# A graph-attention kernel on one core: the softmax normalisation of all batches moved from GpSimd to VectorE

## The chip, the core and the metric

The kernel runs on one core of a Trainium2 chip. A core has five engines that run their own instruction streams and wait for one another through semaphores: TensorE (PE: matmuls; PEld is its weight load), VectorE (DVE), ScalarE (ACT), GpSimd (POOL), and SyncE (SP), which here only issues DMAs. The metric is the device time of one execution in microseconds. The kernel before takes 727.28 us (median of three runs, 727.01 to 727.44).

## What is computed

One layer of masked graph attention over 16 batches of 512 nodes with 256 features and 8 heads, then a residual sum and a layer norm. Everything is float32 at the interface.

```python
q = heads(x @ Wq); k = heads(x @ Wk); v = heads(x @ Wv)
scores = jnp.einsum('bhnd,bhmd->bhnm', q, k) / sqrt_dk
scores = jnp.where(mask, scores, -jnp.inf)          # mask from adj
attn = jax.nn.softmax(scores, axis=-1)
out = jnp.einsum('bhnm,bhmd->bhnd', attn, v)
x = _layernorm(x + jax.nn.relu(out.reshape(b, n, d)) @ Wo, axis=-1)
```

## The kernel before

**Tiles.** A batch has 8 heads in two groups g of four, and 512 nodes in four tiles t of 128, so 32 score tiles of 128x512, counted n = g, t, head. PE makes each tile twice. The plain one (`scores`, L490, bank `ps_s`, two banks in turn) exists only for its row maximum: DVE adds the mask and takes the maximum (`maximum`, L751: a custom instruction and a read of its accumulator into `row_max`). The transposed one (`scores_transposed`, L509, bank `ps_st`, three banks) has the maxima of the tile folded in; ACT takes its exponential into `probs_t` (L658). PE then multiplies by the values (`probs_times_v`, L525, bank `ps_pv`).

**Normalisation.** Softmax is divided out at the end. POOL adds the exponentials of the four t of a group into `probs_sum` (`sum_probs`, L888: t = 1, 2 and 3, four instructions each, one per head). PE sums `probs_sum` over its rows (`denominators`, L544), DVE transposes that (`turn`, L789), inverts it (`invert`, L794) and spreads the reciprocals to the shape of the output (`spread`, L801, tile `inv_t`). ACT copies `ps_pv` with the ReLU into `attn_t[g]` (`copy_pv`, L700). Then `attn_t` is multiplied by `inv_t` in place: by POOL in L901 for all batches but the last, by DVE in L807 for the last. PE multiplies by `Wo` (`project_out`, L606). The norm needs one power on POOL (`rstd`, L894), from which DVE makes `shift` (L834).

**Order.** Nothing is scheduled automatically. Every engine runs the same loop of periods, one per batch, of 32 positions each. At position p PE issues the transposed scores of tile p + 8 of batch b, then the plain scores of tile p of batch b + 1; ACT the exponential of tile p + 8; DVE the maximum of tile p of batch b + 1; POOL the sums whose last exponential is tile p + 8. All other jobs are put behind a position by tables of numbers: `EXTRA` for PE, `SCALAR_EXTRA`, `VECTOR_EXTRA`, `GPSIMD_EXTRA`; an entry (17, "attn", 0, 0) reads: behind position 17, job attn, group 0, of this period's batch (-1: the batch before). The names ending in LAST serve the period of the last batch. An engine works its list strictly in order, so an instruction that waits holds all behind it.

**The places in question.** For group 1, `turn`, `invert` and `spread` stand behind positions 0 and 1 of the next period; for group 0, behind positions 17, 17 and 18. Below, s(n) is the plain score matmul of tile n and max(n) the maximum of it. PE's s(n) waits until max(n - 2) has been read out, since there are two banks:

```python
wait(pe, max_done, b.count(TILES, n - 1))
pe.matmul(ps_s[n % 2][:, :], ...)
```

On POOL the sums of group 1 of t = 2 are due behind position 19, directly behind the multiplication at position 17; they wait for the exponential of tile 27 and for the sums of t = 1. On DVE the mask of the batch after next is made (L774) behind positions 12, 21 and 25. The multiplication reads two tiles in SBUF; the mask one, in int32; `shift` two, of four columns.

Of the kernel before, what the change touches and what calls it, by code (L numbers as in the profile page):

```python
# [9 lines left out]
ALU = mybir.AluOpType  # L10
# [59 lines left out]
def place(n):  # L70

    return n // (NT * HG), n // HG % NT, n % HG

def tile_at(b, n):

    return b.plus(n // TILES), n % TILES

def timed(name, b):  # L80

    first, second, steady, last, end = TABLES[name]
    if b.off < 0:
        return first if b.off < -1 else second
    if b.off < B - 1:
        return steady
    return last if b.off == B - 1 else end

def wait(eng, sem, value):  # L90

    if value > 0:
        eng.wait_ge(sem, value)
# [9 lines left out]
def run_periods(eng, period):  # L103

    for b in range(FIRST, LAST + 1):
        period(Batch(b))
# [56 lines left out]

SCALAR_EXTRA_END = [(0, "evac", 1, -1), (9, "rows", 0, -1)]

GPSIMD_EXTRA = [(0, "attn", 1, -1), (10, "rstd", 0, -1), (17, "attn", 0, 0)]

GPSIMD_EXTRA_FIRST = []

GPSIMD_EXTRA_SECOND = []  # L170

GPSIMD_EXTRA_LAST = [(9, "attn", 1, -1), (12, "rstd", 0, -1)]

GPSIMD_EXTRA_END = [(19, "rstd", 0, -1)]

VECTOR_EXTRA = [(0, "turn", 1, -1), (1, "invert", 1, -1), (1, "spread", 1, -1), (2, "x_t", 0, 2), (8, "out", 0, -1),
                (8, "stats", 0, -1), (9, "out", 1, -1), (9, "x_t", 1, 2), (10, "stats", 1, -1), (12, "mask", 0, 2),
                (12, "mask", 1, 2), (13, "mean", 0, -1), (13, "qk", 0, 2), (15, "shift", 0, -1), (15, "qk", 1, 2),
                (17, "turn", 0, 0), (17, "invert", 0, 0), (18, "spread", 0, 0), (21, "mask", 2, 2),
                (25, "mask", 3, 2), (31, "qk", 2, 2), (31, "qk", 3, 2)]  # L180

VECTOR_EXTRA_FIRST = [(2, "x_t", 0, 2), (9, "x_t", 1, 2), (12, "mask", 0, 2), (12, "mask", 1, 2), (13, "qk", 0, 2),
                      (15, "qk", 1, 2), (21, "mask", 2, 2), (25, "mask", 3, 2)]
# [2 lines left out]
                       (12, "mask", 1, 2), (13, "qk", 0, 2), (15, "qk", 1, 2), (21, "mask", 2, 2),  # L186
                       (25, "mask", 3, 2), (31, "qk", 2, 2), (31, "qk", 3, 2)]

VECTOR_EXTRA_LAST = [(-1, "turn", 1, -1), (1, "invert", 1, -1), (1, "spread", 1, -1), (8, "out", 0, -1),
                     (8, "stats", 0, -1), (9, "out", 1, -1), (11, "stats", 1, -1), (16, "turn", 0, 0),  # L190
                     (16, "mean", 0, -1), (18, "shift", 0, -1), (20, "invert", 0, 0), (26, "spread", 0, 0),
                     (26, "attn", 0, 0)]

VECTOR_EXTRA_END = [(-1, "turn", 1, -1), (2, "invert", 1, -1), (7, "spread", 1, -1), (7, "attn", 1, -1),
                    (9, "out", 0, -1), (10, "out", 1, -1), (11, "stats", 0, -1), (12, "stats", 1, -1),
# [4 lines left out]
          "SCALAR_EXTRA": (SCALAR_EXTRA_FIRST, SCALAR_EXTRA_SECOND, SCALAR_EXTRA, SCALAR_EXTRA_LAST, SCALAR_EXTRA_END),  # L200
          "GPSIMD_EXTRA": (GPSIMD_EXTRA_FIRST, GPSIMD_EXTRA_SECOND, GPSIMD_EXTRA, GPSIMD_EXTRA_LAST, GPSIMD_EXTRA_END),
          "VECTOR_EXTRA": (VECTOR_EXTRA_FIRST, VECTOR_EXTRA_SECOND, VECTOR_EXTRA, VECTOR_EXTRA_LAST, VECTOR_EXTRA_END),
          "SYNC_JOBS": (SYNC_JOBS_FIRST, SYNC_JOBS_SECOND, SYNC_JOBS, SYNC_JOBS_LAST, SYNC_JOBS_END)}
# [3 lines left out]
def graph_attention(nc, x, adj, wq, wk, wv, wo, out):  # L207
    with ExitStack() as ctx:
        def sb(name, shape, dt):
            return ctx.enter_context(nc.sbuf_tensor(name, shape, dt))  # L210
# [4 lines left out]
        def sem(name):  # L215
            return ctx.enter_context(nc.semaphore(name))
# [14 lines left out]
        mask = [sb(f"mask{p}", [P, NT, N], BF16) for p in range(2)]  # L231
# [19 lines left out]
        inv_t = sb("inv_t", [P, N], F32)  # L251
        inv_den = sb("inv_den", [P, N // DK], F32)
        attn_t = [sb(f"attn_t{g}", [P, N], F32) for g in range(G)]
        stats = sb("stats", [P, NT, 6], F32)
        mean_var = sb("mean_var", [P, NT, 2], F32)
        var_eps = sb("var_eps", [P, NT], F32)
        rstd = sb("rstd", [P, NT], F32)
        shift = sb("shift", [P, NT], F32)
# [35 lines left out]
        pv_copied = sem("pv_copied")  # L294
# [11 lines left out]
        inv_den_made = sem("inv_den_made")  # L306
        attn_ready = sem("attn_ready")
# [24 lines left out]
        def in_parts(b):  # L332

            return b.off == B - 1

        def slot_of(g, t):
            return (g * NT + t) % SLOTS
# [27 lines left out]
        def sums_alone(b):  # L365

            return b.off == B - 1
# [15 lines left out]
        def wait_short_bank(eng, b, job, part, rel):  # L383

            if own_bank(job, b.plus(rel)):
                return
            period, bank = b, bank_number(job, part)
            while period.off > FIRST:
                in_bank = [(j, p, r) for _, j, p, piece, r in timed("EXTRA", period)
                           if (j, p, r) in SHORT and piece == 0 and bank_number(j, p) == bank  # L390
                           and period.plus(r).exists and not own_bank(j, period.plus(r))]
                if period is b:
                    in_bank = in_bank[:in_bank.index((job, part, rel))]
                if in_bank:
                    job, part, rel = in_bank[-1]
                    s, per = SHORT_READ[job]
                    wait(eng, s, period.plus(rel).count(per, part + 1))
                    return
                period = period.plus(-1)
# [5 lines left out]
        def _(sp):  # L405
# [42 lines left out]
            def store(b, _):  # L448
                wait_apart(sp, normed, b.count(NT, NT), sp_passed)
                sp.dma_start(out_v[b.index], y_of(b)).then_inc(out_stored, 16)  # L450
# [281 lines left out]
        def _(dve):  # L732
# [44 lines left out]
            def seed(b, n):  # L777

                if by_dve(b, n) and seeds_before(n + 1) > seeds_before(n):
                    dve.wait_ge(probs_ready, b.count(TILES, bank_before(n) + 1))  # L780
                    dve.tensor_copy(ps_st[n % ST_BANKS][:, :], mask_t[b.parity][:, place(n)[1], :]).then_inc(late_seeded, 1)
# [66 lines left out]
            def period(b):  # L848
                if b.off == -1:
                    split_weights(2)  # L850
                for pos in range(-1, TILES):
# [3 lines left out]
                    if batch.exists and pos >= 0:  # L855
                        seed(batch, n)
                    for after, job, part, rel in timed("VECTOR_EXTRA", b):
                        if after == pos and b.plus(rel).exists:
# [5 lines left out]
        @block.gpsimd  # L864
        def _(pool):
            for n, idt in enumerate((ident, ident_bf)):
                pool.memset(idt[:, :], 0.0).then_inc(zeroed, 1)
                pool.wait_ge(zeroed, n + 1)
                pool.affine_select(out=idt[:, :], in_=idt[:, :], compare_op=ALU.not_equal, fill=1.0, base=0,
                                   pattern=[[-1, P]], channel_multiplier=1).then_inc(idents_made, 1)  # L870
            for p in range(2):
                pool.wait_ge(idents_made if p == 0 else ones_row_made, 2 - p)
                pool.memset(k_pack[p][ROWS:P, :, :].bitcast(F32), 1.0).then_inc(ones_row_made, 1)
            pool.wait_ge(ones_row_made, 2)
            pool.wait_ge(consts_made, 1)

            def sum_probs(b, g, t):

                if t == 1:
                    wait(pool, den_ready, b.count(2, g - 1))  # L880
                pool.wait_ge(probs_ready, b.count(TILES, HG * (g * NT + t + 1)))
                if t == 1:
                    so_far = probs_t[:, slot_of(g, 0), :, :]
                else:
                    so_far = probs_sum[g][:, :, :]
                    pool.wait_ge(probs_summed, b.count(2 * (NT - 1), (NT - 1) * g + t - 1))
                for i in range(HG):
                    ins = pool.tensor_tensor(probs_sum[g][:, i, :], so_far[:, i, :], probs_t[:, slot_of(g, t), i, :],  # L888
                                             ALU.add)
                ins.then_inc(probs_summed, 1)  # L890

            def reciprocal_std(b, _):
                pool.wait_ge(var_eps_made, b.count(1, 1))
                pool.tensor_tensor(rstd[:, :], var_eps[:, :], minus_half[:, :], ALU.pow).then_inc(rstd_made, 1)  # L894

            def normalise(b, g):
                if in_parts(b):
                    return
                pool.wait_ge(pv_copied, b.count(2, g + 1))
                pool.wait_ge(inv_den_made, b.count(2, g + 1))  # L900
                pool.tensor_tensor(attn_t[g][:, :], attn_t[g][:, :], inv_t[:, :], ALU.mult).then_inc(attn_ready, 1)  # L901

            jobs = {"rstd": reciprocal_std, "attn": normalise}

            def period(b):
                for pos in range(-1, TILES):
                    batch, n = tile_at(b, pos + LEAD)
                    g, t, i = place(n)
                    if batch.exists and i == HG - 1 and t > 0 and pos >= 0 and not sums_alone(batch):
                        sum_probs(batch, g, t)  # L910
                    for after, job, part, rel in timed("GPSIMD_EXTRA", b):
                        if after == pos and b.plus(rel).exists:
                            jobs[job](b.plus(rel), part)

            run_periods(pool, period)
# [19 lines left out]
```

## Time and profile before

| | before |
|---|---|
| median of 3 runs | 727.28 us |
| profiled execution: time, span | 728.76 us, 727.0 us |
| busy in the span: PE, DVE, ACT, POOL | 692.6, 579.4, 588.2, 517.7 us |
| one period of one batch | about 42.5 us |
| multiplications by the reciprocals | 30 on POOL (1284 ns each), 2 on DVE (692 ns each) |

The profile records one execution. Its span runs from the first to the last instruction; the time includes what lies around it. In rows of instructions the first number is the start in us from the span's start, the second the duration in us; in square brackets stands how long the engine was idle before it and what ended that.
### The profile page before, as it was taken

The page shows a single profiled execution, that of the slowest core. Times are in us where ns is not written, and L with a number is a line of the kernel's source. Part 1 is how long each engine was busy: PE and PEld are TensorE (multiplying, and loading weights), DVE is VectorE, ACT ScalarE, POOL GpSimd, SP SyncE. Part 2 cuts the span into 40 slices and gives each one's busy share as a digit, 9 for nine tenths or more (in the row PEclk, how much of TensorE's full clock was granted, in tenths as well). Part 3 has the DMA queues.
Part 4 walks back from the last instruction along what each step waited for, and adds up shares of the span by engine and source line. Part 5 has one row for each costly group of instructions (what it writes and reads, how often), then busy time and mean ns, then how long its engine had stood idle before and what let it go on. Part 6 is the DMA issues. An engine that isn't in the chain of part 4 may idle for free.

```text
span 727.0 us, 12502 instructions
## 1 busy us (share of the span) xinstructions
PE 692.6 (95%) x3636; PEld 406.6 (56%) x3696; DVE 579.4 (80%) x1498; ACT 588.2 (81%) x1137; POOL 517.7 (71%) x416
## 2 busy tenths in 40 slices
PE   7799999999999999999999999999999999999994
PEld 6455556556655655665565566556555655645442
DVE  4678788788888978887897888889788888978664
ACT  3149888979798897979889797988979798898852
POOL 4008887878788687878878787886878788788600
PEclk9669999999999999999999999999999999999998
DMA  8777664666658466675855566684566758545101
GB/s 239 159 167 126 138 167 111 171 119 163 150 124 210 111 172 118 169 147 123 215 112 168 117 159 157 121 214 111 168 119 163 151 124 215 110 119 81 59 30 58
DMA packets 98947, 102.80 MB, mean 141 GB/s; under 512 B 40000, under 2 KB 66112, under 8 KB 98880
## 3 DMA queue, kind: packets, MB, share of 16 engines
q1 hardware_dynamic: 97792, 100.95, 59.6%
q10 hardware_dynamic: 1088, 1.05, 0.4%
q8 instruction: 30, 0.49, 0.3%
q14 instruction: 37, 0.30, 0.2%
HBM read 34.60 MB, written 8.39 MB: 59 GB/s over the span
## 4 chain that ended last, share of the span: by engine, by line
PE 80%; DVE 7%; ACT 5%; issue 5%; DMA 1%; SPq 0%; POOLq 0%; POOL 0%; DVEq 0%; ACTq 0%
PE ps_st L509 17%; PE ps_s L490 17%; PE ps_pv L525 16%; PE ps_short L565 9%; PE ps_short L606 7%; PE ps_short L578 6%; DVE ps_s L751 5%; PE ps_short L544 4%; ACT probs_t L658 2%; PE ps_short L554 2%; PE ps_st L513 2%; ACT ps_st L668 1%; DVE lo_q L765 1%; PE ps_short L585 1%; DMA k_pack<-lo_k 1%
## 5 line engine op out<-in xcount | busy, mean ns | idle before, releaser
L751 DVE CUSTOM_DVE_ANT_0 ps_s<-ps_s,mask 128x512 f32<-128x512 f32 x512 | 352.0, 698 | 106.5 <-PE ps_s L490 102.2
L658 ACT ACTIVATE probs_t<-ps_st 128x512 f32<-128x512 f32 x512 | 303.6, 600 | 85.2 <-PE ps_st L509 77.9
L888 POOL TENSOR_TENSOR probs_sum<-probs_sum,probs_t 128x512 f32<-128x512 f32 x240 | 305.8, 1305 | 12.4 <-ACT probs_t L658 8.0
L490 PE MATMUL ps_s<-k_pack,q_pack 96*128 96x512 f32 x512 | 232.2, 455 | 11.0 <-DVE row_max L751 8.9
L509 PE MATMUL ps_st<-q_pack,k_pack 97*128 97x512 f32 x512 | 224.2, 441 | 2.9 <-ACT ps_st L668 2.5
L668 ACT CAST ps_st<-mask_t 128x512 f32<-128x512 bf16 x368 | 219.8, 597 | 2.4 <-ACT probs_t L658 0.4
L888 POOL TENSOR_TENSOR probs_sum<-probs_t 128x512 f32<-128x512 f32 x120 | 150.1, 1280 | 91.1 <-ACT probs_t L658 91.1
L509 PEld LDWEIGHTS ps_st<-q_pack,k_pack 97*128 97x128 f32 x512 | 96.9, 190 | 103.7 <-issue 46.6
L525 PE MATMUL ps_pv<-probs_t,v_sb 128*32 128x512 f32 x1024 | 130.1, 601 | 1.1 <-ACT attn_t L700 1.1
L490 PEld LDWEIGHTS ps_s<-k_pack,q_pack 96*128 96x128 f32 x512 | 100.7, 197 | 34.7 <-DVE row_max L751 21.2
L894 POOL TENSOR_TENSOR rstd<-var_eps,minus_half 128x4 f32<-128x4 f32 x16 | 16.3, 1018 | 79.0 <-DVE var_eps L830 79.0
L751 DVE DVE_READ_ACCUMULATOR2_ANT row_max<- 128x1 f32 x512 | 71.5, 140 | 0.0
L606 PE MATMUL ps_short<-w_o,attn_t 128*128 128x256 f32 x248 | 61.4, 379 | 0.8 <-DVE attn_t L807 0.8
L901 POOL TENSOR_TENSOR attn_t<-attn_t,inv_t 128x512 f32<-128x512 f32 x30 | 38.5, 1284 | 21.0 <-DVE inv_t L801 21.0
L525 PEld LDWEIGHTS ps_pv<-probs_t,v_sb 128*32 128x32 f32 x1024 | 23.7, 108 | 51.0 <-issue 46.5
L606 PEld LDWEIGHTS ps_short<-w_o,attn_t 128*128 128x128 f32 x248 | 46.8, 189 | 8.9 <-DVE attn_t L807 1.2
L774 DVE TENSOR_SCALAR mask<-adj_in 128x512 bf16<-128x512 int32 x64 | 43.9, 709 | 0.0
L544 PE MATMUL ps_short<-probs_sum,ones 128*32 128x512 f32 x240 | 32.5, 614 | 5.0 <-DVE lo_q L765 5.0
L578 PE MATMUL ps_short<-w_hi_v,x_hi 128*128 128x256 f32 x128 | 36.2, 283 | 1.0 <-DVE x_lo L759 1.0
L578 PE MATMUL ps_short<-w_lo_v,x_hi 128*128 128x256 f32 x128 | 36.1, 282 | 0.0
L578 PE MATMUL ps_short<-w_hi_v,x_lo 128*128 128x256 f32 x128 | 36.0, 282 | 0.0
L707 ACT ACTIVATE y<-y,shift,rstd 128x256 f32<-128x256 f32 x60 | 34.4, 600 | 0.0
(106 smaller groups left out, 733.7 us busy)
## 6 DMA issues: line engine op xcount, KB each, us to landing
adj_in<-in_adj SPq DMA_DIRECT2D x32, 512.0 KB, 4.3
q_pack<-hi_q SPq DMA_DIRECT2D x64, 256.0 KB, 4.1
k_pack<-hi_k SPq DMA_DIRECT2D x64, 256.0 KB, 5.5
q_pack<-lo_q SPq DMA_DIRECT2D x32, 256.0 KB, 3.7
k_pack<-lo_k SPq DMA_DIRECT2D x32, 256.0 KB, 5.9
x_in<-in_x SPq DMA_DIRECT2D x30, 256.0 KB, 3.1
y<-in_x SPq DMA_DIRECT2D x15, 512.0 KB, 3.9
out<-y SPq DMA_DIRECT2D x15, 512.0 KB, 3.4
```

What stands on the lines that cost most here:

```text
L490: pe.matmul(ps_s[n % 2][:, :], q_pack[b.parity][0:ROWS, g * HG + i, t * P:(t + 1) * P], k_pack[b.parity][0:ROWS, g * HG + i, :], start=Tru ...
L509: mm = pe.matmul(bank[:, :], k_pack[b.parity][0:ROWS + 1, g * HG + i, t * P:(t + 1) * P], q_pack[b.parity][0:ROWS + 1, g * HG + i, :], sta ...
L525: mm = pe.matmul(ps_pv[i * DK:(i + 1) * DK, :], v_sb[b.parity][:, t, h * DK:(h + 1) * DK], probs_t[:, slot_of(g, t), i, :], start=(t == 0) ...
L544: mm = pe.matmul(bank[i * DK:(i + 1) * DK, :], ones[:, :], probs_sum[g][:, i, :], start=True, stop=True)
L565: mm = pe.matmul(bank[:, :], w[n][:, k, cols], xt[b.parity][:, k, :], start=(k == 0 and i == 0), stop=(k == KT - 1 and i == 2))
L578: mm = pe.matmul(bank[:, i * D:(i + 1) * D], xt[b.parity][:, k, at], w["v"][:, k, :], start=(k == 0 and p == 0), stop=(k == KT - 1 and p = ...
L606: mm = pe.matmul(bank[:, i * D:(i + 1) * D], attn_t[g][:, t * P:(t + 1) * P], w_o[:, g, :], start=(g == 0), stop=(g == G - 1), skip_group_ ...
L658: act.activation(probs_t[:, slot_of(g, t), i, :], ps_st[n % ST_BANKS][:, :], ACT.Exp, scale=SCALE).then_inc(probs_ready, 1)
L668: act.copy(ps_st[n % ST_BANKS][:, :], mask_t[b.parity][:, place(n)[1], :]).then_inc(mask_seeded, 1)
L751: dve.tensor_tensor_reduce(ps_s[n % 2][:, :], ps_s[n % 2][:, :], mask[b.parity][:, t, :], 1.0, -3.0e38, ALU.add, ALU.max, row_max[b.parity ...
L774: dve.tensor_scalar(mask[b.parity][:, t, :], adj_in[:, t % 2, :], 0, MASKED, ALU.is_equal, ALU.mult).then_inc(mask_made, 1)
L888: ins = pool.tensor_tensor(probs_sum[g][:, i, :], so_far[:, i, :], probs_t[:, slot_of(g, t), i, :], ALU.add)
```

## The change

The multiplication is taken off POOL in all batches and put on DVE, as the next job behind `spread`: behind position 1 for group 1 of the batch before, behind position 18 for group 0. In the last batch's period, group 1 of the batch before moves from position 9 of POOL to position 1 of DVE. The function on DVE (`normalise`, L807) was there for the last batch; POOL's goes away. POOL keeps the sums and the power.

```diff
-GPSIMD_EXTRA = [(0, "attn", 1, -1), (10, "rstd", 0, -1), (17, "attn", 0, 0)]
+GPSIMD_EXTRA = [(10, "rstd", 0, -1)]
...
-GPSIMD_EXTRA_LAST = [(9, "attn", 1, -1), (12, "rstd", 0, -1)]
+GPSIMD_EXTRA_LAST = [(12, "rstd", 0, -1)]
...
-VECTOR_EXTRA = [(0, "turn", 1, -1), (1, "invert", 1, -1), (1, "spread", 1, -1), (2, "x_t", 0, 2), (8, "out", 0, -1),
...
+VECTOR_EXTRA = [(0, "turn", 1, -1), (1, "invert", 1, -1), (1, "spread", 1, -1), (1, "attn", 1, -1), (2, "x_t", 0, 2),
...
-            def normalise(b, g):
-                if in_parts(b):
-                    return
-                pool.wait_ge(pv_copied, b.count(2, g + 1))
-                pool.wait_ge(inv_den_made, b.count(2, g + 1))
-                pool.tensor_tensor(attn_t[g][:, :], attn_t[g][:, :], inv_t[:, :], ALU.mult).then_inc(attn_ready, 1)
-
-            jobs = {"rstd": reciprocal_std, "attn": normalise}
+            jobs = {"rstd": reciprocal_std}
```

The order on DVE around position 18 of a period, before (L751 ISA is a maximum and its read-out):

```order
L794 RECIPROCAL inv_den<-den_t 128x16 [waits den_turned]
L751 ISA ps_s,row_max<-ps_s,mask 128x512 [waits scores_ready]
L751 ISA row_max 128x1
L801 STREAM_TRANSPOSE inv_t<-inv_den 128x512 [waits den_inverted,attn_ready]
L751 ISA ps_s,row_max<-ps_s,mask 128x512 [waits scores_ready]
L751 ISA row_max 128x1
```

and now:

```order
L794 RECIPROCAL inv_den<-den_t 128x16 [waits den_turned]
L751 ISA ps_s,row_max<-ps_s,mask 128x512 [waits scores_ready]
L751 ISA row_max 128x1
L801 STREAM_TRANSPOSE inv_t<-inv_den 128x512 [waits den_inverted,attn_ready]
L807 TENSOR_TENSOR attn_t<-attn_t,inv_t 128x512 [waits inv_den_made,pv_copied]
L751 ISA ps_s,row_max<-ps_s,mask 128x512 [waits scores_ready]
L751 ISA row_max 128x1
```

The multiplication now stands ahead of max(19). The order on POOL around the same place, before (each first instruction of four carries the waits):

```order
L888 TENSOR_TENSOR probs_sum<-probs_t 128x512 [waits probs_ready]
L888 TENSOR_TENSOR probs_sum<-probs_t 128x512 x3
L901 TENSOR_TENSOR attn_t<-attn_t,inv_t 128x512 [waits inv_den_made,pv_copied]
L888 TENSOR_TENSOR probs_sum<-probs_sum,probs_t 128x512 [waits probs_summed,probs_ready]
L888 TENSOR_TENSOR probs_sum<-probs_sum,probs_t 128x512 x3
```

and now:

```order
L888 TENSOR_TENSOR probs_sum<-probs_t 128x512 [waits probs_ready]
L888 TENSOR_TENSOR probs_sum<-probs_t 128x512 x3
L888 TENSOR_TENSOR probs_sum<-probs_sum,probs_t 128x512 [waits probs_summed,probs_ready]
L888 TENSOR_TENSOR probs_sum<-probs_sum,probs_t 128x512 x3
L888 TENSOR_TENSOR probs_sum<-probs_sum,probs_t 128x512 [waits probs_summed,probs_ready]
```

POOL no longer waits for `inv_t` between the sums of t = 1 and t = 2.

## Rows read from the trace of the kernel before

**Rows 1.** The page, part 1: busy us (share of the span) xinstructions
```profile
PE 692.6 (95%) x3636; PEld 406.6 (56%) x3696; DVE 579.4 (80%) x1498; ACT 588.2 (81%) x1137; POOL 517.7 (71%) x416
```

**Rows 2.** The page, part 4: the chain that ended last, shares by engine
```profile
PE 80%; DVE 7%; ACT 5%; issue 5%; DMA 1%; SPq 0%; POOLq 0%; POOL 0%; DVEq 0%; ACTq 0%
```

**Rows 3.** Groups by line and shape: busy us, mean ns, idle before it
```profile
L901 POOL TENSOR_TENSOR attn_t<-attn_t,inv_t 128x512 f32<-128x512 f32 x30 | 38.5, 1284 | 21.0 <-DVE inv_t L801 21.0
L807 DVE TENSOR_TENSOR attn_t<-attn_t,inv_t 128x512 f32<-128x512 f32 x2 | 1.4, 692 | 0.2
```

**Rows 4.** One line each, shift and mask: duration ns min/median/max
```profile
L834 DVE SCALAR_TENSOR_TENSOR shift<-mean_var,rstd x16: 157/1129/1130, 117.0 to 722.3; 128x4 f32<-128x4 f32 x16
L774 DVE TENSOR_SCALAR mask<-adj_in x64: 407/424/1567, 8.5 to 639.3; 128x512 bf16<-128x512 int32 x64
```

**Rows 5.** Instructions in order of time, DVE's shift and mask beside POOL's sums
```profile
370.94 1.28 POOL L888 TENSOR_TENSOR probs_sum<-probs_t 128x512 f32<-128x512 f32 x1 [0.85 <-ACT probs_t L658]
...
371.11 1.13 DVE L834 SCALAR_TENSOR_TENSOR shift<-mean_var,rstd 128x4 f32<-128x4 f32 x1
...
384.81 1.28 POOL L888 TENSOR_TENSOR probs_sum<-probs_sum,probs_t 128x512 f32<-128x512 f32 x1
...
384.83 1.55 DVE L774 TENSOR_SCALAR mask<-adj_in 128x512 bf16<-128x512 int32 x1
...
386.06 1.45 POOL L888 TENSOR_TENSOR probs_sum<-probs_sum,probs_t 128x512 f32<-128x512 f32 x1
```

**Rows 6.** Instructions in order of time around position 18, four engines
```profile
376.11 0.70 DVE L801 STREAM_TRANSPOSE inv_t<-inv_den 128x512 f32<-128x512 f32 x1
376.74 0.67 DVE L751 CUSTOM_DVE_ANT_0 ps_s<-ps_s,mask 128x512 f32<-128x512 f32 x1
377.33 0.13 DVE L751 DVE_READ_ACCUMULATOR2_ANT row_max<- 128x1 f32 x1
377.33 0.72 DVE L751 CUSTOM_DVE_ANT_0 ps_s<-ps_s,mask 128x512 f32<-128x512 f32 x1
377.97 0.14 DVE L751 DVE_READ_ACCUMULATOR2_ANT row_max<- 128x1 f32 x1
...
376.12 0.60 ACT L658 ACTIVATE probs_t<-ps_st 128x512 f32<-128x512 f32 x1
...
376.96 1.29 POOL L901 TENSOR_TENSOR attn_t<-attn_t,inv_t 128x512 f32<-128x512 f32 x1 [1.01 <-DVE inv_t L801]
...
377.77 0.40 PE L490 MATMUL ps_s<-k_pack,q_pack 96*128 96x512 f32 x1
...
378.29 0.59 PE L490 MATMUL ps_s<-k_pack,q_pack 96*128 96x512 f32 x1
```

**Rows 7.** Instructions in order of time, an exponential and the sum it releases; the last multiplication
```profile
397.15 0.60 ACT L658 ACTIVATE probs_t<-ps_st 128x512 f32<-128x512 f32 x1
...
397.82 4.98 POOL L888 TENSOR_TENSOR probs_sum<-probs_sum,probs_t 128x512 f32<-128x512 f32 x4 [0.58 <-ACT probs_t L658]
...
714.73 0.71 DVE L801 STREAM_TRANSPOSE inv_t<-inv_den 128x512 f32<-128x512 f32 x1
715.55 0.69 DVE L807 TENSOR_TENSOR attn_t<-attn_t,inv_t 128x512 f32<-128x512 f32 x1
```

**Rows 8.** Instructions in order of time, s(28) and the maximum ahead of it
```profile
386.91 0.13 DVE L751 DVE_READ_ACCUMULATOR2_ANT row_max<- 128x1 f32 x1
...
387.10 0.50 PE L490 MATMUL ps_s<-k_pack,q_pack 96*128 96x512 f32 x1 [0.46 <-DVE row_max L751]
```

**Rows 9.** Instructions in order of time around position 1, DVE, POOL and PE
```profile
394.71 0.71 DVE L801 STREAM_TRANSPOSE inv_t<-inv_den 128x512 f32<-128x512 f32 x1
395.87 0.70 DVE L751 CUSTOM_DVE_ANT_0 ps_s<-ps_s,mask 128x512 f32<-128x512 f32 x1 [0.45 <-PE ps_s L490]
...
394.72 1.28 POOL L888 TENSOR_TENSOR probs_sum<-probs_t 128x512 f32<-128x512 f32 x1
...
397.41 0.39 PE L490 MATMUL ps_s<-k_pack,q_pack 96*128 96x512 f32 x1
```

More of the change, by code:

```diff
@@ L164 @@
 SCALAR_EXTRA_END = [(0, "evac", 1, -1), (9, "rows", 0, -1)]
-GPSIMD_EXTRA = [(0, "attn", 1, -1), (10, "rstd", 0, -1), (17, "attn", 0, 0)]
+GPSIMD_EXTRA = [(10, "rstd", 0, -1)]
 GPSIMD_EXTRA_FIRST = []
 GPSIMD_EXTRA_SECOND = []
-GPSIMD_EXTRA_LAST = [(9, "attn", 1, -1), (12, "rstd", 0, -1)]
+GPSIMD_EXTRA_LAST = [(12, "rstd", 0, -1)]
 GPSIMD_EXTRA_END = [(19, "rstd", 0, -1)]
-VECTOR_EXTRA = [(0, "turn", 1, -1), (1, "invert", 1, -1), (1, "spread", 1, -1), (2, "x_t", 0, 2), (8, "out", 0, -1),
[L177 to L180, printed above, removed]
+VECTOR_EXTRA = [(0, "turn", 1, -1), (1, "invert", 1, -1), (1, "spread", 1, -1), (1, "attn", 1, -1), (2, "x_t", 0, 2),
+                (8, "out", 0, -1), (8, "stats", 0, -1), (9, "out", 1, -1), (9, "x_t", 1, 2), (10, "stats", 1, -1),
+                (12, "mask", 0, 2), (12, "mask", 1, 2), (13, "mean", 0, -1), (13, "qk", 0, 2), (15, "shift", 0, -1),
+                (15, "qk", 1, 2), (17, "turn", 0, 0), (17, "invert", 0, 0), (18, "spread", 0, 0), (18, "attn", 0, 0),
+                (21, "mask", 2, 2), (25, "mask", 3, 2), (31, "qk", 2, 2), (31, "qk", 3, 2)]
 VECTOR_EXTRA_FIRST = [(2, "x_t", 0, 2), (9, "x_t", 1, 2), (12, "mask", 0, 2), (12, "mask", 1, 2), (13, "qk", 0, 2),
@@ L187 @@
                        (25, "mask", 3, 2), (31, "qk", 2, 2), (31, "qk", 3, 2)]
[L189 to L192, printed above, removed]
+VECTOR_EXTRA_LAST = [(-1, "turn", 1, -1), (1, "invert", 1, -1), (1, "spread", 1, -1), (1, "attn", 1, -1),
+                     (8, "out", 0, -1), (8, "stats", 0, -1), (9, "out", 1, -1), (11, "stats", 1, -1),
+                     (16, "turn", 0, 0), (16, "mean", 0, -1), (18, "shift", 0, -1), (20, "invert", 0, 0),
+                     (26, "spread", 0, 0), (26, "attn", 0, 0)]
 VECTOR_EXTRA_END = [(-1, "turn", 1, -1), (2, "invert", 1, -1), (7, "spread", 1, -1), (7, "attn", 1, -1),
```

## The prediction, made before the changed kernel was run

> **What bounds the kernel now.** First the busy times: PE is busy in 95% of the span, DVE in 80%, ACT in 81%, POOL in 71% [rows 1]. Then the chain of work that ended last: 80% of it is PE, 7% DVE, 5% ACT, and POOL has no share that shows [rows 2]. So time is won or lost only where PE stands still, and POOL's relief of 30 multiplications of 1284 ns [rows 3] is worth nothing by itself. The question is what the same multiplication does on DVE: PE's plain scores s(n) wait for the maximum max(n-2), so whatever stands ahead of a maximum on DVE can stop PE. I therefore read, in order of time, one steady period (359.5 to 402 us) at the two places where the multiplication now stands, on DVE, POOL, ACT and PE together.
>
> **The parts with one answer.** POOL loses 30 instructions; PE, ACT and SP keep theirs in the same order. No DMA is issued or moved by it. `project_out` gets its input no later than now, since in the period read DVE would be done before POOL's 1.29 us were over at position 1, and at position 18 the output projection is half a period away. ACT's copy that the multiplication waits for was done by then at both places, as POOL's multiplication shows: it waited for `inv_t` alone [rows 3]. DVE gets 30 instructions of 692 ns, a price taken from the last batch [rows 3], where POOL adds nothing.
>
> **What the price is while POOL adds.** The trace has no multiplication on DVE beside a running POOL sum. Its nearest relatives are `shift`, which also reads two SBUF tiles, and the mask. `shift` has four columns and takes 157 ns at best, but 1129 ns at the median [rows 4]. One of them: POOL's sum runs from 370.94 to 372.22, `shift` is issued at 371.11 and ends at 372.24, 0.02 us behind it [rows 5]. The mask takes 0.42 us at the median and up to 1.57 [rows 4]; one is issued at 384.83, just behind the start of a sum that ends at 386.09, and ends at 386.38, 0.29 behind it [rows 5]. So such an instruction on DVE waits until the running POOL instruction is over, and one only; it then ends about 0.14 us earlier behind that than it takes alone (0.16 - 0.02, 0.42 - 0.29). POOL's next sum is stretched in turn (1.45 instead of 1.28 us, [rows 5]). The ends of the price are 0.69 us (no wait) and 1.28 + 0.55 = 1.83 us (a whole sum); which it is depends on the moment.
>
> The Trainium skill states a rule that speaks against this change ("SBUF — State Buffer", section "SBUF: two separate sides"): a DVE operation in a two-port mode, or with two SBUF inputs, and a GpSimd operation that reads SBUF exclude each other for the whole instruction, and whichever starts first keeps the ports. By that rule the sum below comes to about 25 us, without it to about 10. The trace agrees on `shift` and the mask; no row shows it for this multiplication.
>
> **Position 18, group 0.** Now: `spread` starts at 376.11 and max(19) at 376.74, max(20) at 377.33; their read-outs end at 377.46 and 378.11. PE starts s(21) at 377.77 and s(22) at 378.29 [rows 6]. From the end of a read-out to the PE start that it releases are 0.06 us (386.91 + 0.13 to 387.10, [rows 8]). So PE has 0.25 us to spare at s(21) and 0.12 at s(22).
> Who comes first? On DVE a multiplication follows `spread` by 0.82 us from start to start [rows 7], so it would be issued at 376.93. POOL, freed of its own multiplication (which it began at 376.96 after 1.01 us of idling, [rows 6]), goes straight to the sums of t = 2; these wait for the exponential that ends at 376.12 + 0.60 = 376.72 [rows 6], and follow such an end by 0.07 us [rows 7]: 376.79. POOL wins by 0.14 us. Both sides hang on PE's matmuls of the same position, so I expect the same winner in every batch.
> Then the first sum runs to 376.79 + 1.28 = 378.07, the multiplication ends at 378.07 + 0.55 = 378.62, and max(19) starts 0.08 earlier, as max(19) now does behind `spread`: 378.54, which is 1.80 us late. Its read-out ends 0.72 us after its start, s(21) follows 0.06 later: 379.32, late by 1.55. max(20) starts 0.59 after max(19) and is read out 0.78 after that: 379.91, s(22) at 379.97 instead of 378.29, late by 1.68. Behind max(19) and max(20) DVE is back in step, because it has idle time that waits for PE. PE has nothing to catch up with; it is simply 1.68 us late.
> This happens in the periods of batches 0 to 14: 15 x 1.68 = 25.2 us. If DVE came first, or did not wait: the multiplication runs 376.93 to 377.62, max(19) starts at 377.54 (0.80 late), s(22) at 377.54 + 0.59 + 0.78 + 0.06 = 378.97, late by 0.68, so 15 x 0.68 = 10.2 us. I take the first, because the nearest rows, `shift` and the mask, wait.
>
> **Position 1, group 1.** `spread` starts at 394.71, so the multiplication is issued at 395.53; the running sum ends at 394.72 + 1.28 = 396.00 [rows 9], the multiplication at 396.55, and max(2) starts at 396.47 instead of 395.87, where DVE now waits 0.45 us for PE [rows 9]. It is read out 0.78 later, and s(4) could start at 397.31; it starts at 397.41 now [rows 9]. Cost nothing, with 0.1 us of cover left. If the sum began later, the wait would be up to 0.8 us longer (1.28 instead of 0.47) and about 0.7 us per batch would come through, 15 x 0.7 = 10.5 us. In the last batch's period POOL adds nothing, so there it costs at most its own 0.69 us [rows 3]; I take 0.
>
> **What comes back.** The mask at position 25 holds PE's s(28) up by 0.46 us, because it waits for nearly a whole sum (1.55 us, [rows 5, 8]). Relative to PE the sums move: their second one is stretched by the multiplication, their last four begin when the later exponential is there, and I place the mask some 0.25 us deeper into a sum than now. It can give back between nothing and 0.46 us in each of 14 batches with such a mask (0 to 6.4 us); the mask already passes unhindered in a few batches, where it could lose the same. I take 2 us.
>
> **Sum.** 25.2 - 2 = 23 us on a span of 727.0 (728.76 us for the whole profiled execution). The timed runs have 727.28 as median, 1.5 below the profiled one; I add the difference to the median: about 750 us. From the bounds of the mask and the last batch the forecast's own range is 727.3 + 25.2 - 6.4 to 727.3 + 25.2 + 1, so 746 to 754.
>
> **Rivals.**
> Own length only: DVE gets in ahead of the sum at position 18, or a multiplication does not wait for POOL as `shift` does. For it: POOL leads by only 0.14 us. Against it: that gap hangs on one position of PE. 727.3 + 10.2 = 737.5 us.
> Faster: POOL is the one that matters; its sums come 1.4 us earlier, the mask at position 25 meets a gap between two sums, and DVE's idle time takes the multiplication. It gives up to 14 x 0.46 = 6.4 us: 721 to 725. It decides for itself only if max(19) and max(20) are late by less than the 0.12 us that PE has to spare; even without any wait they would be late by 0.80. The Trainium skill's rule on this side ("GPSIMD Engine Reference", section "Engine selection") sends elementwise work on a tile to VectorE, since GpSimd is about twice as slow with two inputs; the rows agree on the lengths (1284 and 692 ns) but say nothing of who waits.
> No difference: the lateness at position 18 is taken back by stalls that PE has anyway further on. Against it: the only stall of size there is the 0.46 us at s(28). 726 to 729 us.
> More: position 1 pays as well, as worked out above, 750 + 10 = 760 us; this would also be the place of a multiplication that loses to two sums in a row, which no row shows.
>
> **How the numbers follow.** Forecast 0.72, own length only 0.13, faster 0.03, no difference 0.04, more 0.08. A measurement of this kernel can tell about 0.2% (1.5 us) from no change. Slower by more: 0.72 + 0.13 + 0.08 = 0.93; the same 0.04; faster 0.03. The forecast alone holds less than 8 in 10, so the range goes down to the own-length case, 737, and up to 755.
>
> **What would show it.** In the profile after: L807 32 times, with 0.69 us in the last batch, about 1.7 us at position 18 and 1.0 at position 1, each ending 0.55 us behind the end of a sum; s(21) idle for about 1.5 us on DVE's `row_max`, 15 times; a period of some 44 us; `shift` unchanged. If L807 shows 0.69 us at position 18, the wait or the race was wrong; if it shows 1.7 and PE's idle time before L490 does not grow by some 20 us, PE's dependence was; if PE's granted clock falls behind the new stall, the time is above the range for a reason that this sum leaves out.

## The result: 752.17 us, slower by 3.3%, and where the time stands in the profile after

| | before | after |
|---|---|---|
| median | 727.22 us (727.01 to 727.44) | 752.17 us (750.87 to 752.30) |
| ratio, 95% interval | 1 | 1.0327 (1.0300 to 1.0355) |
| profiled execution: time, span | 728.76, 727.0 us | 752.12, 750.3 us |
| one period, ten of the thirteen steady ones | about 42.47 us | about 44.0 us |

The forecast was 750 us in a range of 737 to 755. The median before is that of four runs here, of three in the table above. The time of an execution goes with its mean granted clock (1 is 2.4 GHz): of thirteen more runs of the kernel before, the five at 0.985 and 0.986 took 726.1 to 726.7 us and the two at 0.978 and 0.979 took 729.3 and 729.4, and the two profiled executions had 0.979 (before) and 0.981 (after). The page after, part 1 (busy us, share of the span, instructions), and of part 4 the shares of the chain that ended last:

```profile
PE 695.7 (93%) x3696; PEld 405.9 (54%) x3696; DVE 616.5 (82%) x1528; ACT 589.7 (79%) x1137; POOL 484.2 (65%) x386
...
PE 75%; DVE 12%; issue 9%; ACT 2%; DMA 1%; SPq 0%; DVEq 0%; POOLq 0%; POOL 0%; ACTq 0%
```

Against [rows 1, 2]: POOL is 33.5 us less busy, DVE 37.1 us more, and PE's busy time has hardly moved while the span grew by 23.3. The relief and the load are nearly equal; the time comes from PE standing still (the waits that follow). On the chain PE falls from 80% to 75%, DVE rises from 7% to 12% and "issue" from 5% to 9%. "issue" is time for which no releaser shows, and here it is a wait, as the chain below shows.

The waits by who waited for whom (us in total, times, longest), first before, then after:

```profile
PE ps_s L490 <- DVE row_max L751: 8.9, 19, 0.8
```

```profile
PE ps_s L490 <- DVE row_max L751: 30.0, 40, 1.4
```

So 21.1 of the 23.3 us stand at the plain scores, behind DVE's maximum. Added up by tile over the rows of L490 in both traces, s(21) idles 21.3 us in 15 times, where no wait showed before, and s(28), behind the mask, 3.9 us in 14 times, where it had 5.0 in 11. The multiplication is dearer on DVE than it was on POOL. First its group (busy us, mean ns, idle before it), then its line with duration ns min/median/max, after:

```profile
L807 DVE TENSOR_TENSOR attn_t<-attn_t,inv_t 128x512 f32<-128x512 f32 x32 | 41.5, 1298 | 3.9 <-DVE inv_t L801 0.5
```

```profile
L807 DVE TENSOR_TENSOR attn_t<-attn_t,inv_t x32: 692/1044/1708, 80.1 to 738.9; 128x512 f32<-128x512 f32 x32
```

POOL took 1284 ns [rows 3]; DVE takes 1298 on average, for an instruction that alone takes 692. The place, in order of time (start us, us), position 18 of the period that answers to [rows 6], DVE, POOL, ACT and PE after:

```profile
386.83 0.71 DVE L801 STREAM_TRANSPOSE inv_t<-inv_den 128x512 f32<-128x512 f32 x1
386.83 0.60 ACT L658 ACTIVATE probs_t<-ps_st 128x512 f32<-128x512 f32 x1
...
387.51 1.29 POOL L888 TENSOR_TENSOR probs_sum<-probs_sum,probs_t 128x512 f32<-128x512 f32 x1 [0.84 <-ACT probs_t L658]
...
387.65 1.70 DVE L807 TENSOR_TENSOR attn_t<-attn_t,inv_t 128x512 f32<-128x512 f32 x1
...
388.76 1.71 POOL L888 TENSOR_TENSOR probs_sum<-probs_sum,probs_t 128x512 f32<-128x512 f32 x1
...
389.27 0.69 DVE L751 CUSTOM_DVE_ANT_0 ps_s<-ps_s,mask 128x512 f32<-128x512 f32 x1
...
390.07 0.51 PE L490 MATMUL ps_s<-k_pack,q_pack 96*128 96x512 f32 x1 [1.42 <-DVE row_max L751]
...
390.72 0.57 PE L490 MATMUL ps_s<-k_pack,q_pack 96*128 96x512 f32 x1
```

POOL's sum starts 0.14 us ahead of the multiplication and ends at 388.80. The multiplication ends at 389.35, 0.55 behind it. max(19) starts 0.08 before that end, and PE's s(21) has stood idle for 1.42 us when it starts. POOL's next sum, which starts while DVE's instruction is under way, takes 1.71 instead of 1.28 us. The chain that ended last, at the same place (start us, us, what):

```profile
387.65 0.06 DVE attn_t L807
387.71 0.21 issue
387.92 0.02 DVEq L100
387.94 1.33 issue
389.27 0.69 DVE ps_s L751
389.96 0.07 DVE row_max L751
```

No semaphore stands for the wait on POOL, so the chain can't name POOL. It files the time under "issue", and the waits name `row_max`, an innocent instruction behind the one that was held. Only the duration of L807, set beside POOL's rows, points at the cause.

A steady period before, then one after (length, then the busy time of PE, PEld, DVE, ACT and POOL, the granted clock, DMA share, GB/s):

```profile
359.50:402.00 42.50, 41.66 (x224) 24.77 (x227) 35.70 (x92) 37.30 (x73) 33.96 (x28) 1.00 0.65 150
```

```profile
370.20:414.20 44.00, 41.94 (x228) 24.72 (x227) 37.90 (x94) 37.29 (x73) 31.72 (x26) 1.00 0.60 145
```

A period has 1.5 us more than before, PE's busy time 0.3 more, and the granted clock stays at its full level, 2.4 GHz, in spite of the new stall.

### The profile page after: what moved, and what is told of

It is laid out like the page before. It is cut to its first block, busy times and chain, and to the rows that moved or that the text cites. A ratio compares the mean times of both kernels' runs of the same rounds, so it can differ in the third digit from the quotient of the medians.

```text
span 750.3 us, 12562 instructions
## 1 busy us (share of the span) xinstructions
PE 695.7 (93%) x3696; PEld 405.9 (54%) x3696; DVE 616.5 (82%) x1528; ACT 589.7 (79%) x1137; POOL 484.2 (65%) x386
## 4 chain that ended last, share of the span: by engine, by line
PE 75%; DVE 12%; issue 9%; ACT 2%; DMA 1%; SPq 0%; DVEq 0%; POOLq 0%; POOL 0%; ACTq 0%
PE ps_pv L525 16%; PE ps_st L509 15%; PE ps_s L490 15%; PE ps_short L565 9%; DVE ps_s L751 7%; PE ps_short L606 7%; PE ps_short L544 4%; PE ps_st L513 3%; PE ps_short L578 3%; PE ps_short L554 2%; DVE lo_q L765 1%; DVE inv_t L801 1%; DVE row_max L751 1%; PE ps_short L585 1%; DMA k_pack<-lo_k 1%
## 5 line engine op out<-in xcount | busy, mean ns | idle before, releaser
L751 DVE CUSTOM_DVE_ANT_0 ps_s<-ps_s,mask 128x512 f32<-128x512 f32 x512 | 352.1, 699 | 96.4 <-PE ps_s L490 91.4
L888 POOL TENSOR_TENSOR probs_sum<-probs_sum,probs_t 128x512 f32<-128x512 f32 x240 | 309.6, 1321 | 42.3 <-ACT probs_t L658 38.2
L490 PE MATMUL ps_s<-k_pack,q_pack 96*128 96x512 f32 x512 | 232.3, 455 | 31.6 <-DVE row_max L751 30.0
L490 PEld LDWEIGHTS ps_s<-k_pack,q_pack 96*128 96x128 f32 x512 | 99.8, 195 | 61.7 <-DVE row_max L751 46.9
L525 PE MATMUL ps_pv<-probs_t,v_sb 128*32 128x512 f32 x1024 | 130.1, 601 | 0.0
L751 DVE DVE_READ_ACCUMULATOR2_ANT row_max<- 128x1 f32 x512 | 71.7, 140 | 0.0
L525 PEld LDWEIGHTS ps_pv<-probs_t,v_sb 128*32 128x32 f32 x1024 | 23.7, 108 | 49.9 <-issue 42.7
L513 PE MATMUL ps_st<-mask_t,ident_bf 128*128 128x512 bf16 x128 | 50.6, 395 | 0.0
L807 DVE TENSOR_TENSOR attn_t<-attn_t,inv_t 128x512 f32<-128x512 f32 x32 | 41.5, 1298 | 3.9 <-DVE inv_t L801 0.5
L774 DVE TENSOR_SCALAR mask<-adj_in 128x512 bf16<-128x512 int32 x64 | 42.3, 683 | 0.0
```

The lines of the kernel that those rows point to most:

```text
L490: pe.matmul(ps_s[n % 2][:, :], q_pack[b.parity][0:ROWS, g * HG + i, t * P:(t + 1) * P], k_pack[b.parity][0:ROWS, g * HG + i, :], start=Tru ...
L513: mm = pe.matmul(bank[:, :], ident_bf[:, :], mask_t[b.parity][:, t, :], start=False, stop=True, skip_group_check=True)
L525: mm = pe.matmul(ps_pv[i * DK:(i + 1) * DK, :], v_sb[b.parity][:, t, h * DK:(h + 1) * DK], probs_t[:, slot_of(g, t), i, :], start=(t == 0) ...
L751: dve.tensor_tensor_reduce(ps_s[n % 2][:, :], ps_s[n % 2][:, :], mask[b.parity][:, t, :], 1.0, -3.0e38, ALU.add, ALU.max, row_max[b.parity ...
```

## The experiments

The theory: DVE's multiplication with two tiles in SBUF waits until the POOL sum that is running is over. At position 18 the sum is always just ahead, the whole delay comes through at PE, and at position 1 it is hidden. The rivals: it is only the multiplication's own length (0.69 us ahead of a maximum); it is the length of the sum that it competes with, shared in proportion to size; position 1 pays as well; POOL's freed time has a price or a gain of its own.

**Only group 1 on DVE** (position 1; group 0 stays on POOL), an edit to the kernel before:

```diff
-GPSIMD_EXTRA = [(0, "attn", 1, -1), (10, "rstd", 0, -1), (17, "attn", 0, 0)]
+GPSIMD_EXTRA = [(10, "rstd", 0, -1), (17, "attn", 0, 0)]
...
-VECTOR_EXTRA = [(0, "turn", 1, -1), (1, "invert", 1, -1), (1, "spread", 1, -1), (2, "x_t", 0, 2), (8, "out", 0, -1),
+VECTOR_EXTRA = [(0, "turn", 1, -1), (1, "invert", 1, -1), (1, "spread", 1, -1), (1, "attn", 1, -1), (2, "x_t", 0, 2), (8, "out", 0, -1),
...
```

> Only the multiplication of group 1 (behind position 1) goes to VectorE; that of group 0 stays on GpSimd behind position 17. Theory (the loss is made at position 18): L807 takes about 1.0 us there, because it is issued in the middle of a sum, max(2) is late by 0.6 us, which idle time covers: 726 to 729 us. Rival (each of the two places costs about half of the 25 us, since the same instruction stands in front of a maximum at both): 738 to 741 us.

Measured: 727.76 us beside 727.59, ratio 1.0011 (0.9988 to 1.0034). Its line of the multiplication (duration ns min/median/max) and its waits at L490:

```profile
L807 DVE TENSOR_TENSOR attn_t<-attn_t,inv_t x17: 691/1036/1047, 98.4 to 715.6; 128x512 f32<-128x512 f32 x17
```

```profile
PE ps_s L490 <- DVE row_max L751: 10.0, 23, 0.8
```

The multiplication waits for a sum here too (1.04 us at the median, of which 0.35 are wait), and it costs nothing that can be measured. That position 1 pays 10 us, as the rival had it, is out.

**Only group 0 on DVE** (position 18; group 1 stays on POOL), an edit to the kernel before:

```diff
-GPSIMD_EXTRA = [(0, "attn", 1, -1), (10, "rstd", 0, -1), (17, "attn", 0, 0)]
+GPSIMD_EXTRA = [(0, "attn", 1, -1), (10, "rstd", 0, -1)]
...
-                (17, "turn", 0, 0), (17, "invert", 0, 0), (18, "spread", 0, 0), (21, "mask", 2, 2),
+                (17, "turn", 0, 0), (17, "invert", 0, 0), (18, "spread", 0, 0), (18, "attn", 0, 0), (21, "mask", 2, 2),
```

> Only the multiplication of group 0 (behind position 18) goes to VectorE; that of group 1 stays on GpSimd. Theory: the whole loss, 749 to 753 us, with L807 at about 1.7 us in 14 or 15 batches and PE idle before L490 by some 20 us more than before. Rival (half at each place): 738 to 741 us.

Measured: 752.24 us beside 727.59, ratio 1.0341 (1.0313 to 1.0369). The same two rows:

```profile
L807 DVE TENSOR_TENSOR attn_t<-attn_t,inv_t x17: 692/1699/1708, 79.9 to 738.6; 128x512 f32<-128x512 f32 x17
```

```profile
PE ps_s L490 <- DVE row_max L751: 29.5, 40, 1.4
```

The whole loss is at position 18: 24.65 us with one half of the change, 24.95 with both.

**DVE first at position 18.** The changed kernel, with POOL's sums of group 1, t = 2, waiting until the multiplication of group 0 is done. Nothing on DVE changes but who comes first:

```diff
+                if g == 1 and t == 2:
+                    pool.wait_ge(attn_ready, b.count(2, 1))
                 pool.wait_ge(probs_ready, b.count(TILES, HG * (g * NT + t + 1)))
```

> The changed kernel with one more wait on GpSimd: the sums of group 1, t = 2, start only when the multiplication of group 0 is done. So the multiplication meets no running sum at position 18. Theory (it waits for the sum that got in 0.14 us earlier): L807 takes 0.69 us there, s(22) is late by 0.68 instead of 1.7 us, 15 x 1.0 = 15 us come back: 735 to 738 us. Rival (the loss is the length of the work put in front of max(19), whatever GpSimd does): 750 to 753 us, as the sums only come later.

Measured: 735.33 us beside 727.59, ratio 1.0106 (1.0073 to 1.0138). Position 18 in order of time (POOL's sums are L890 in this kernel):

```profile
380.04 0.70 DVE L801 STREAM_TRANSPOSE inv_t<-inv_den 128x512 f32<-128x512 f32 x1
...
380.86 0.69 DVE L807 TENSOR_TENSOR attn_t<-attn_t,inv_t 128x512 f32<-128x512 f32 x1
...
381.63 1.27 POOL L890 TENSOR_TENSOR probs_sum<-probs_sum,probs_t 128x512 f32<-128x512 f32 x1 [1.75 <-DVE attn_t L807]
...
382.27 0.50 PE L490 MATMUL ps_s<-k_pack,q_pack 96*128 96x512 f32 x1 [0.41 <-DVE row_max L751]
...
382.92 0.54 PE L490 MATMUL ps_s<-k_pack,q_pack 96*128 96x512 f32 x1
```

With POOL quiet the same instruction in the same place takes 0.69 us, and s(21) idles 0.41 instead of 1.42. So 16.8 us of the 25 go. Not all of that is the multiplication's wait: s(21)'s idle time falls from 21.3 to 6.5 us, and s(28)'s, which is the mask's doing, from 3.9 us to 1.5 (3 times). s(22) starts 2.88 us behind `spread`, 0.70 later than before; the prediction's rival "own length only" had 0.68 for it, 10.2 us in all, and 737.5 us for the time. It came out 2 us lower, which fits the mask (the mean of its line, L774, is 572 ns there, 709 before).

**32 columns.** The changed kernel, with the multiplication cut to a sixteenth; 480 of 512 columns are left undivided:

```diff
-                dve.tensor_tensor(attn_t[g][:, :], attn_t[g][:, :], inv_t[:, :], ALU.mult).then_inc(attn_ready, 1)
+                dve.tensor_tensor(attn_t[g][:, 0:DK], attn_t[g][:, 0:DK], inv_t[:, 0:DK], ALU.mult).then_inc(attn_ready, 1)
```

> The changed kernel with the multiplication cut to 32 of its 512 columns, in all batches (the other 480 columns of each attn_t stay undivided by the softmax denominators). Theory (it waits for the whole running sum whatever its own size): alone about 0.2 us, at position 18 still 1.1 to 1.2 us, ending within 0.1 us of the end of a sum; s(22) late by 1.68 - 0.5 = 1.2 us, 15 x 1.2 = 18 less 2 us: 741 to 746 us. Rival (the loss goes with the length of the instruction): 0.2 us, s(22) late by about 0.2 us: 728 to 731 us.

Measured: 744.91 us beside 727.50, ratio 1.0223 (1.0197 to 1.0249). Its line, and position 18 in order of time:

```profile
L807 DVE TENSOR_TENSOR attn_t<-attn_t,inv_t x32: 192/536/1204, 80.7 to 732.5; 128x32 f32<-128x32 f32 x32
```

```profile
341.38 1.29 POOL L888 TENSOR_TENSOR probs_sum<-probs_sum,probs_t 128x512 f32<-128x512 f32 x1 [0.84 <-ACT probs_t L658]
...
341.52 1.20 DVE L807 TENSOR_TENSOR attn_t<-attn_t,inv_t 128x32 f32<-128x32 f32 x1
...
342.64 0.69 DVE L751 CUSTOM_DVE_ANT_0 ps_s<-ps_s,mask 128x512 f32<-128x512 f32 x1
```

An instruction of 0.19 us takes 1.20, and ends at 342.72, 0.05 behind the end of the sum (342.67). With a sixteenth of the work, 17.4 of 25 us are still there. So DVE's instruction waits until the whole instruction of POOL is over, whatever its own size; the two do not share in proportion to size.

**One input.** The changed kernel, with the multiplication replaced by DVE's block transpose of `attn_t` in place, which has nearly the same length and one SBUF input; the division is left out:

```diff
-                dve.tensor_tensor(attn_t[g][:, :], attn_t[g][:, :], inv_t[:, :], ALU.mult).then_inc(attn_ready, 1)
+                dve.transpose(attn_t[g][:, :], attn_t[g][:, :]).then_inc(attn_ready, 1)
```

> The changed kernel with the multiplication by the reciprocals replaced, in all batches, by a 32x32 block transpose of attn_t in place: an instruction of the same shape and about the same length (0.71 us) with one SBUF input. This leaves the division by the softmax denominators out of the computation. GpSimd is untouched. Theory (two SBUF inputs are what waits for a running sum; the spread itself, of this kind, takes 0.71 us always): 0.71 us at position 18 although a sum is running, 735 to 738 us. Rival (any VectorE instruction at this moment waits, or its place alone costs the time): 1.7 us and 750 to 753 us.

Measured: 733.37 us beside 727.59, ratio 1.0082 (1.0056 to 1.0108). Its line, and position 18 in order of time:

```profile
L807 DVE STREAM_TRANSPOSE attn_t<-attn_t x32: 710/711/714, 78.8 to 719.9; 128x512 f32<-128x512 f32 x32
```

```profile
379.03 1.30 POOL L888 TENSOR_TENSOR probs_sum<-probs_sum,probs_t 128x512 f32<-128x512 f32 x1 [0.84 <-ACT probs_t L658]
...
379.17 0.71 DVE L807 STREAM_TRANSPOSE attn_t<-attn_t 128x512 f32<-128x512 f32 x1
...
380.57 0.50 PE L490 MATMUL ps_s<-k_pack,q_pack 96*128 96x512 f32 x1 [0.41 <-DVE row_max L751]
```

POOL's sum is again 0.14 us ahead, and the transpose runs beside it in its 0.71 us. So it did all 29 times that a sum was running; three of the 32 met none. That POOL is busy, or the place in the order, is thus not enough. The time is a little below the expectation (735 to 738 us); s(28) idles once here (0.4 us), where it did 11 times before.

A transpose is another operation than a multiplication, so the number of inputs is not the only thing that this run changes. The same operation with one input in SBUF is in every kernel: `add_residual` (L816) adds a bank of TensorE's results (`ps_short`) to a tile in SBUF. Its line, and one of them with POOL's sum, in the trace after:

```profile
L816 DVE TENSOR_TENSOR y<-ps_short,y x30: 679/686/691, 107.1 to 722.5; 128x512 f32<-128x512 f32 x30
```

```profile
373.67 1.29 POOL L888 TENSOR_TENSOR probs_sum<-probs_sum,probs_t 128x512 f32<-128x512 f32 x1
...
373.70 0.69 DVE L816 TENSOR_TENSOR y<-ps_short,y 128x512 f32<-128x512 f32 x1
```

It is issued 0.03 us behind the start of a sum, ends while the sum runs, and neither is longer than usual. Of two instructions of one operation and size, the one with two tiles in SBUF waits and the one with one does not.

**The multiplication behind position 24**, between two masks, where DVE waits for PE; otherwise the changed kernel:

```diff
-                (15, "qk", 1, 2), (17, "turn", 0, 0), (17, "invert", 0, 0), (18, "spread", 0, 0), (18, "attn", 0, 0),
-                (21, "mask", 2, 2), (25, "mask", 3, 2), (31, "qk", 2, 2), (31, "qk", 3, 2)]
+                (15, "qk", 1, 2), (17, "turn", 0, 0), (17, "invert", 0, 0), (18, "spread", 0, 0),
+                (21, "mask", 2, 2), (24, "attn", 0, 0), (25, "mask", 3, 2), (31, "qk", 2, 2), (31, "qk", 3, 2)]
```

> The changed kernel with the multiplication of group 0 put behind position 24 instead of 18, where VectorE idles 1.76 us in every batch while PE works on 16 value matmuls. Theory: it still waits for a running sum (L807 between 0.7 and 1.8 us there), but the wait lies in idle time: the 25 us come back; the mask behind position 25 then meets another moment of the sums, which decides between 722 and 729 us. Rival (VectorE is simply too full with 30 more instructions, wherever they stand): 745 us or more.

Measured: 723.20 us beside 727.50, ratio 0.9931 (0.9910 to 0.9952): faster than both kernels. Around position 24 in order of time, and its waits:

```profile
379.47 1.66 DVE L807 TENSOR_TENSOR attn_t<-attn_t,inv_t 128x512 f32<-128x512 f32 x1
...
381.37 0.70 DVE L751 CUSTOM_DVE_ANT_0 ps_s<-ps_s,mask 128x512 f32<-128x512 f32 x1 [0.24 <-PE ps_s L490]
...
381.99 0.58 DVE L774 TENSOR_SCALAR mask<-adj_in 128x512 bf16<-128x512 int32 x1
```

```profile
PE ps_pv L525 <- ACT attn_t L700: 4.7, 13, 0.4
PE ps_s L490 <- DVE row_max L751: 4.3, 10, 0.8
PE ps_short L544 <- DVE lo_q L765: 4.1, 14, 0.5
```

The multiplication waits for POOL as long as ever (it takes 1.66 us) and holds nothing up, because max(25) still waits 0.24 us for PE behind it. And the mask behind position 25, which took 1.55 us before [rows 5], meets the end of a sum and takes 0.58. The waits at L490 fall below those of before (4.3 against 8.9 us); those of the value matmuls for ACT's copy (L525) rise from 1.1 to 4.7.

**One mask behind position 24 instead of 25**, an edit to the kernel before; the multiplications stay on POOL:

```diff
-                (25, "mask", 3, 2), (31, "qk", 2, 2), (31, "qk", 3, 2)]
+                (24, "mask", 3, 2), (31, "qk", 2, 2), (31, "qk", 3, 2)]
```

> The kernel before, with one edit: the mask behind position 25 moves to position 24, into the same idle time. Theory (it waits for a sum there as the multiplication did, and PE's 0.46 us at s(28) is that wait): the wait is covered, 0.37 to 0.46 us less in 11 to 14 batches: 721 to 723 us. Rival (the stall at s(28) has another cause, such as ScalarE's pace): 726 to 728 us.

Measured: 723.47 us beside 727.50, ratio 0.9931 (0.9909 to 0.9954), half a microsecond above the expected range. Around position 24, and its waits:

```profile
380.34 1.39 DVE L774 TENSOR_SCALAR mask<-adj_in 128x512 bf16<-128x512 int32 x1
...
382.24 0.70 DVE L751 CUSTOM_DVE_ANT_0 ps_s<-ps_s,mask 128x512 f32<-128x512 f32 x1 [0.51 <-PE ps_s L490]
```

```profile
PE ps_pv L525 <- ACT attn_t L700: 4.8, 13, 0.4
PE ps_short L544 <- DVE lo_q L765: 4.0, 14, 0.4
PE ps_s L490 <- DVE row_max L751: 3.9, 8, 0.8
```

The mask waits nearly as long as before, now in DVE's idle time (0.51 us are left over). Both kernels end at the same time, with the same waits left. So the 4 us of the run before this one are most simply read as the mask's, and the multiplication's move off POOL adds nothing to them. What the waits that are left cost was not tried.

## Why the prediction was right, and which of its steps were off

**The bound.** Right: POOL's relief shows no gain (with half of it, in the run with group 1 alone, the time stayed), and the time follows PE's idle time at L490.

**Who comes first at position 18.** Right: a lead of 0.14 us was worked out for POOL, and 387.65 - 387.51 = 0.14 is what stands there. The run with DVE first shows that this order is worth some 15 of the 16.8 us that it gave back (s(21): 21.3 to 6.5).

**The price.** Right: 1.69 us was the estimate (378.62 - 376.93), 1.70 is measured; at position 1 it was 1.02, and 1.04 is measured. All 29 multiplications that were issued beside a running sum end 0.55 us behind it. The price was taken from `shift` and the mask, the nearest rows, and not from the 0.69 us of the last batch. The Trainium skill ("SBUF — State Buffer", section "SBUF: two separate sides") says that a GpSimd operation and a DVE operation in a two-port mode shut each other out for the whole instruction, and that two SBUF inputs on DVE do the same against a GpSimd operation that reads SBUF. The runs agree on the two inputs: 1.70 and 1.20 us with two, 0.71 (the transpose) and 0.69 (L816) with one. The mask reads one tile and waits as well; which mode it runs in no run here shows.

**From the multiplication to PE.** Right: max(19) starts 2.44 us behind the start of `spread`, where it was 0.63, so it is 1.81 late (1.80 worked out). s(21) is 1.58 late (1.55), s(22) 1.71 (1.68).

**Position 1.** Right: no cost that shows, by the run with group 1 alone (ratio 1.0011).

**What comes back.** The right direction, and half the size. The mask behind position 25, after, and the score that waits for it:

```profile
397.24 1.35 DVE L774 TENSOR_SCALAR mask<-adj_in 128x512 bf16<-128x512 int32 x1
...
399.32 0.50 PE L490 MATMUL ps_s<-k_pack,q_pack 96*128 96x512 f32 x1 [0.26 <-DVE row_max L751]
```

s(28) idles 0.26 us instead of 0.46 [rows 8], so 0.20 come back. Ten of the thirteen periods between the two projections below grow by 1.71 - 0.20, about 1.5 us. The other three were shorter before (42.10 us instead of 42.47), because the mask met no sum there; now it does, and they grow by 1.9. The prediction named that loss ("could lose the same") and did not work it out. Over all periods the idle time at s(28) goes from 5.0 to 3.9 us, so 1.1 us come back where the prediction took 2.

The thirteen periods can be timed by the output projections at their two ends, from the chain (start us, us, what), before:

```profile
105.41 1.73 PE ps_short L606 x8
...
656.31 1.73 PE ps_short L606 x8
```

and after:

```profile
106.26 1.73 PE ps_short L606 x8
...
678.10 1.73 PE ps_short L606 x8
```

These thirteen periods grow by 571.84 - 550.90 = 20.9 us, or 1.61 each; ahead of them 0.85 us are added, behind them 1.5. Together that is the 23.3 us of the span, where the sum said 23.

**The steps that missed: the mask's term, and from the span to the median.** The prediction added its 23 us to the median of before, which lay 1.5 us below the profiled execution. For the kernel after, the profiled execution lies at the median (752.12 and 752.17), so the medians differ by 24.95 us, and the forecast is 2.2 us low. Against the profiled execution (728.76 + 23 = 751.8) the sum was 0.4 us off, but that closeness is in part luck: the two executions were profiled at unequal granted clocks (0.979 and 0.981), a difference that goes with some 1 us in the runs of the kernel before. With its terms as measured (1.71 us a batch, 1.1 back) the sum would be 15 x 1.71 - 1.1 = 24.6 us. What is left between that and 23.3 or 24.95 is of the size that the clock moves, and its cause stays open.

**A smaller miss.** In the first batch the multiplication is issued 1.20 us behind `spread` instead of 0.82, and takes 1.33; that all 15 batches would be alike was wrong. s(21) idles 1.41 us there all the same, and why the multiplication is issued late I have not followed.

**The rivals.** "Own length only" is what the runs with DVE first and with one input show, and they take 735 and 733 us. "Faster" was right about the one thing it needed: a maximum that has time to spare. It is not at position 18, where there are 0.12 us, but at position 24, where the same multiplication gives 723.2 us. The Trainium skill's advice ("GPSIMD Engine Reference", section "Engine selection") that elementwise work on a tile belongs on VectorE rests on lengths, and on those the rows agree, 692 against 1284 ns; with its waits, DVE's instruction took 1298 ns on average and POOL's 1284.

## What to carry to other kernels

Before moving an elementwise instruction with two SBUF inputs onto DVE, look at what POOL runs at the moment of issue: the price is not its own length but up to one whole POOL instruction on top, and here a lead of 0.13 to 0.14 us decided it in 14 of 15 batches. Find it in the line's min/median/max (692/1044/1708 ns here), since no semaphore stands for this wait: the chain calls it "issue" and the list of waits blames the instruction behind. Then look for the places where the instruction after it waits for PE anyway: here that gave 4 us with one mask alone, and no more with the multiplication.

## What the runs showed of the hardware that was not expected

- A wait is as long for 32 columns as for 512: DVE's multiplication of 0.19 us takes 1.20 beside a sum of 1.29, and the four columns of `shift` still take 1.13 at the median.
- A DVE instruction that waits gets in between two sums that POOL has ready back to back. None of the 29 multiplications that met a sum was held by a second one, and at position 18 POOL's next sum is the one that pays (1.71 instead of 1.28 us). Beside a DVE instruction that does not wait (L816) a sum takes its usual 1.29.
- The block transpose of a 128x512 float32 tile in SBUF runs beside a POOL sum without any loss (0.71 us, in all 29 cases), while the mask, also with one SBUF input, takes up to 1.57 us [rows 4]. So the number of inputs does not tell all of it.
- PE's stalls of 1.4 us in each period leave the granted clock at 1.00 in the period shown (44.00 us).
